# Sparse graph attention: mask search 14 tiles ahead, sort stages one step apart, other load order

### What is the reference?

```python
# N = 4096 nodes, D = 512; adj is 0/1, an entry is one with probability 0.000977 (about 4 per row)
h = relu(layernorm(x))
q = h @ Wq.T + bq;  k = key @ Wk.T + bk;  v = value @ Wv.T + bv
scores = (q @ k.T) / sqrt(N) * adj
scores = where(abs(scores) < 1e-5, -1e9, scores)
prob = softmax(scores)
out = x + (prob @ v) @ Wm.T + bm
```

### What does the change do?

`AHEAD` becomes 14. Thirteen tiles (`FIRST`) are searched ahead of the loop, the fourteenth's search is finished in step 0. The steps in which a group is sorted move with `rank_step_of(g)` from 4, 12, 20 to 2, 10, 18; the scatters come one step after that, the load of the sorted records two steps after it and ahead of the step's store and gathers. The four weights are loaded one at a time between masks 1 to 5, the bias columns get a semaphore of their own, and VectorE's first work waits for that alone. Value chunk i waits for the words of tile i + 4 instead of i + 1, and TensorE makes the product of the output weights before it sums value chunks.

```diff
--- before.py
+++ after.py
@@ -31,7 +31,8 @@
 RING = 24
 X_RING = 7
 DIAGS = 12
-AHEAD = 12
+FIRST = 13
+AHEAD = 14
 VECTOR_SLOTS = 2
 LATE_VECTOR_SLOTS = 16
 
@@ -196,6 +197,7 @@
         p_value_sum = p_out
 
         mask_in = [sem(f"mask_in{b}") for b in range(2)]
+        bias_in = sem("bias_in")
         weights_in = sem("weights_in")
         late_weights_in = sem("late_weights_in")
         values_in = [sem(f"values_in{i}") for i in range(J)]
@@ -437,17 +439,22 @@
                     sp.wait_ge(mask_checked, t - 1)
                 sp.dma_start(mask[t % 2][:, :], adj[bass.ts(t, P), :]).then_inc(mask_in[t % 2], 16)
 
+            def load_weight(name, src, arrived):
+                sp.dma_start(raw[name], src.rearrange("(k p) n -> p k n", p=P)).then_inc(arrived, 16)
+
             load_mask(0)
             for i, src in enumerate((bq, bk, bv)):
-                sp.dma_start(bias_cols[:, i, :], src).then_inc(weights_in, 16)
-            for name, src in (("wq", wq), ("wk", wk)):
-                sp.dma_start(raw[name], src.rearrange("(k p) n -> p k n", p=P)).then_inc(weights_in, 16)
+                sp.dma_start(bias_cols[:, i, :], src).then_inc(bias_in, 16)
             load_mask(1)
-            sp.dma_start(raw["wv"], wv.rearrange("(k p) n -> p k n", p=P)).then_inc(late_weights_in, 16)
+            load_weight("wq", wq, weights_in)
             load_mask(2)
-            sp.dma_start(raw["wmT"], wmT.rearrange("(k p) n -> p k n", p=P)).then_inc(late_weights_in, 16)
+            load_weight("wk", wk, weights_in)
+            load_mask(3)
+            load_weight("wv", wv, late_weights_in)
+            load_mask(4)
+            load_weight("wmT", wmT, late_weights_in)
             sp.dma_start(bm_wide[:, :], bm.partition_broadcast(P)).then_inc(late_weights_in, 16)
-            for t in range(3, T):
+            for t in range(5, T):
                 load_mask(t)
             for b in range(X_RING):
                 sp.wait_ge(out_stored[b], 16 * len(range(b, T, X_RING)))
@@ -544,7 +551,7 @@
                     nc.gpsimd.tensor_tensor(rstd[:, j:j + 1], var_eps[:, j:j + 1], half[:, :], ALU.pow).then_inc(rstd_made, 1)
 
             def load_values(i):
-                pool.wait_ge(words_made, i + 1)
+                pool.wait_ge(words_made, i + 4)
                 if i >= 4:
                     pool.wait_ge(values_summed, i - 3)
                 nc.gpsimd.dma_start(value_chunk[i % 4], kv[i * W:(i + 1) * W, D:2 * D].rearrange("(k p) n -> p k n", p=P)
@@ -566,15 +573,15 @@
             gather(1)
             for j in range(T):
                 make_rstd(j + 1)
+                for g in range(1, GROUPS):
+                    if j == rank_step_of(g) + 2:
+                        load_sorted(g)
                 store_out(j - 3)
                 gather_x(j + 3)
                 for g in range(1, GROUPS):
-                    if j == rank_step_of(g):
+                    if j == rank_step_of(g) + 1:
                         scatter_records(g)
                 gather(j + 2)
-                for g in range(1, GROUPS):
-                    if j == rank_step_of(g):
-                        load_sorted(g)
             store_out(T - 3)
             store_out(T - 2)
             store_out(T - 1)
@@ -648,19 +655,20 @@
                                          scale=weight[j % 2][:, s:s + 1]).then_inc(diag_made, 1)
 
             act.wait_ge(consts_made, 1)
-            for t in range(AHEAD - 1):
+            for t in range(FIRST):
                 make_words(t)
                 count_nonzero(t)
-            make_h(0, AHEAD - 1)
+            make_h(0, FIRST)
             turn_h(0)
-            make_words(AHEAD - 1)
-            make_h(1, AHEAD - 1)
-            count_nonzero(AHEAD - 1)
-            make_words(AHEAD)
+            make_words(FIRST)
+            make_h(1, FIRST)
+            count_nonzero(FIRST)
             for j in range(T):
                 turn_h(j + 1)
                 make_h(j + 2, j + AHEAD)
                 exponentials(j)
+                if j == 0:
+                    make_words(AHEAD)
                 count_nonzero(j + AHEAD)
                 turn_ctx(j - 1)
                 diagonals(j)
@@ -879,7 +887,7 @@
 
             nc.vector.memset(ring[:, BLANK:VALUES, :], 0.0).then_inc(ring_blanked, 1)
             dve.wait_ge(consts_made, 1)
-            dve.wait_ge(weights_in, 16 * 5)
+            dve.wait_ge(bias_in, 16 * 3)
             for i, b in enumerate((0, 2)):
                 for c in range(C):
                     nc.vector.tensor_scalar(wide[i][:, c * P:(c + 1) * P], ones[:, :], bias_cols[:, b, c:c + 1], None,
@@ -887,13 +895,13 @@
             for t in range(GROUP):
                 search(t)
                 decode(t)
-                if t == 3:
+                if t == 4:
                     read_scores_weights()
             classify(0)
             read_totals(0)
             make_place(0)
             read_out_weights()
-            for t in range(GROUP, AHEAD):
+            for t in range(GROUP, FIRST):
                 search(t)
                 decode(t)
             find_used(0)
@@ -911,6 +919,9 @@
                         read_totals(g)
                 read_out(j - 2)
                 add_tail(j - 1)
+                if j == 0:
+                    search(FIRST)
+                    decode(FIRST)
                 search(j + AHEAD)
                 make_weights(j)
                 for g in range(1, GROUPS):
@@ -1018,7 +1029,8 @@
                 last.then_inc(values_summed, 1)
 
             pe.wait_ge(consts_made, 1)
-            pe.wait_ge(weights_in, 16 * 5)
+            pe.wait_ge(bias_in, 16 * 3)
+            pe.wait_ge(weights_in, 16 * 2)
             product_of("wq", "wk", False)
             pe.wait_ge(wide_made, 2 * C)
             spread_bias(0, "wk")
@@ -1030,15 +1042,15 @@
                 last = nc.tensor.matmul(p_shift[:, C:C + 1], wide[0][:, k * P:(k + 1) * P], bias_cols[:, 1, k:k + 1],
                                         start=(k == 0), stop=(k == C - 1))
             last.then_inc(products, 1)
-            for i in range(4):
-                sum_values(i)
             pe.wait_ge(late_weights_in, 48)
             product_of("wv", "wmT", True)
             pe.wait_ge(products_read, C + 1)
             spread_bias(1, "wmT").then_inc(products, 1)
+            for i in range(2):
+                sum_values(i)
             sum_totals(0)
             sum_ranks(0)
-            for i in range(4, J):
+            for i in range(2, J):
                 sum_values(i)
             pe.wait_ge(values_summed, J)
             pe.sem_inc(products, 1)
```

### What did one profiled run look like?

How to read it: one execution, slowest core, us unless ns; L and a number is a source line. 1 busy time by engine, 2 the same in 40 slices (tenths; PEclk the granted TensorE clock), 3 DMA queues, 4 the chain that set the end, 5 groups by cost and what they waited for, 6 DMA issues and landing times. The chain is left out here.

```text
span 643.5 us, 6199 instructions
## 1 busy us (share of the span) xinstructions
PE 490.3 (76%) x1456; PEld 248.7 (39%) x1472; DVE 443.8 (69%) x1530; ACT 390.8 (61%) x580; POOL 324.6 (50%) x366
## 2 busy tenths in 40 slices
PE   1989582458899938998999388979996992649970
PEld 0454241224445424444454234444543551324530
DVE  5548587399939766899497659994845557788730
ACT  4679885798679838886789279967322431113210
POOL 2000043776370847766607577656177775584110
PEclk9989977679799878888999779979996997679996
DMA  9999988999874559998855699985125873574000
GB/s 342 397 391 381 382 297 267 347 400 362 300 273 184 202 174 364 427 371 312 294 197 207 221 362 415 370 290 167 63 69 179 294 263 99 171 225 159 33 34 18
DMA packets 42343, 165.77 MB, mean 258 GB/s; under 512 B 12710, under 2 KB 13222, under 8 KB 38208
## 3 DMA queue, kind: packets, MB, share of 16 engines
q0 software_dynamic: 35008, 93.77, 42.1%
q1 hardware_dynamic: 7296, 71.57, 28.9%
HBM read 185.10 MB, written 8.67 MB: 301 GB/s over the span
## 5 line engine op out<-in xcount | busy, mean ns | idle before, releaser
L500 POOL DMA_INDIRECT ring<-in_kv,sorted_record x184 | 189.6, 1031 | 96.1 <-issue 48.7
L973 PE MATMUL bank<-w_out,ctxT 128*128 128x512 f32 x256 | 142.5, 709 | 28.2 <-ACT ctxT L626 28.1
L593 ACT ACTIVATE words<-mask,one_bias 128x4096 uint8<-128x4096 f32 x32 | 118.4, 3700 | 16.4 <-DMA mask<-in_adj 16.4
L949 PE MATMUL bank<-w_scores,hT 128*128 128x512 f32 x256 | 119.4, 611 | 10.6 <-ACT hT L621 10.6
L750 DVE CUSTOM_DVE_ANT_0 product<-ring,q_t 128x512 f32<-128x512 f32 x184 | 116.8, 694 | 9.2 <-DMA ring<-in_kv,sorted_record 8.3
L600 ACT ACTIVATE sign_junk<-mask 128x4096 uint8<-128x4096 uint32 x32 | 115.2, 3601 | 0.0
L986 PE MATMUL bank<-ring,diag 128*128 128x512 f32 x198 | 90.4, 593 | 0.3 <-ACT diag L647 0.3
L973 PEld LDWEIGHTS bank<-w_out,ctxT 128*128 128x128 f32 x256 | 55.3, 227 | 90.2 <-issue 62.6
L949 PEld LDWEIGHTS bank<-w_scores,hT 128*128 128x128 f32 x256 | 48.4, 195 | 74.2 <-issue 53.8
L678 DVE MAX8 cand<-words 128x8 uint32<-128x256 uint32 x128 | 44.8, 412 | 37.8 <-ACT words L593 37.8
L536 POOL DMA_INDIRECT records<-record,place x32 | 33.3, 1041 | 62.9 <-DVE place L726 54.4
(11 more groups left out here) (123 smaller groups left out, 636.2 us busy)
## 6 DMA issues: line engine op xcount, KB each, us to landing
mask<-in_adj SPq DMA_DIRECT2D x32, 2048.0 KB, 9.8
ring<-in_kv POOLq DMA_DIRECT2D x8, 1024.0 KB, 8.4
ring<-in_kv,sorted_record POOLq DMA_INDIRECT x184, 6.2
ring<-in_wq SPq DMA_DIRECT2D x1, 1024.0 KB, 8.6
ring<-in_wk SPq DMA_DIRECT2D x1, 1024.0 KB, 10.7
ring<-in_wv SPq DMA_DIRECT2D x1, 1024.0 KB, 18.6
ring<-in_wmT SPq DMA_DIRECT2D x1, 1024.0 KB, 17.2
records<-record,place POOLq DMA_INDIRECT x32
```

The source lines that it names most:

```text
L500: nc.gpsimd.indirect_dma_start(out=ring[:, position, :], out_offset=None, in_=kv, in_offset=bass.IndirectOffsetOnAxis(ap=sorted_record[:, ...
L593: nc.scalar.activation(words[t % 2][:, :].bitcast(U8), mask[t % 2][:, :], ACT.Relu, scale=EXACT, bias=one_bias[:, :], accum_out=ones_sum[: ...
L949: nc.tensor.matmul(p_proj[j % 2][:, :], hT[:, c, :], w_scores[:, c, :], start=(c == 0), stop=(c == C - 1))
L973: nc.tensor.matmul(p_out[:, :], ctxT[:, c, :], w_out[:, c, :], start=(c == 0), stop=False)
```

### How fast was the old version?

| what | us |
|---|---|
| median of 3 runs | 648.08 |
| the profiled execution's time, its span | 645.25, 643.5 |
| TensorE busy (PE) | 490.3 (76%) |
| VectorE busy (DVE) | 443.8 (69%) |
| ScalarE busy (ACT) | 390.8 (61%) |
| GpSimd busy (POOL) | 324.6 (50%) |
| ScalarE's mask passes, mean of one: words, count | 3.700, 3.601 |
| a product on VectorE, a tail slot on VectorE, mean | 0.694, 0.743 |
| DMA | 165.77 MB, mean 258 GB/s |

### What happened to the run time?

New time over old: 0.9538, so faster.

The changed kernel takes 619.73 us (617.09 to 620.0, 4 runs) against 649.13 us for the kernel before beside it; the ratio is 0.9538, with a 95% interval of 0.9497 to 0.958. It is faster by 29 us; the forecast was 623 us in a range of 606 to 642.

The account below looks back on a forecast made before the run. The prediction held that nothing bounds the loop throughout (TensorE busy 76% of the span), with stalls where a new group has just been sorted. 648.1 - 30 (borders) - 11 (passes) + 8 (prologue) + 8 (tail) = 623 us, range 606 to 642.

Parts of the forecast that it names:

- Three borders at 10 us each, 30 us: At three group borders in the loop, both GpSimd waits should go and x be gathered early: about 10 us saved each.
- Three mask passes off ScalarE in the loop, 11 us: Searching two more tiles before the loop takes three mask passes of 3.7 us off ScalarE in it: 11 us saved.
- The prologue, 8 us: Ahead of the loop, the last value chunk waits for tile 11's words, scatters behind it; first x about 8 us later.
- The longer tail in step 18, 8 us: VectorE adds step 18's weighted values for a sixteen-slot tile; TensorE waits, 8 us lost, half of 17.1 us seen before.
- The forecast of faster: Whole kernel: the change makes it faster, chance 0.86, against 0.06 for the same and 0.08 for slower.

### Why was the prediction right, and where its terms were off?

**The main cause: the sort of a group now runs two steps earlier, so ScalarE no longer stands at the group borders.** Before, GpSimd waited 15.90 us for the places of the next group, scattered the records, waited for them to come back, and gathered the next x only then; ScalarE lost about 10 us at each border. Gathers that needed no new place stood behind the wait too: VectorE waited 4.26 us for key and value rows of the old group. After, the four steps of the first border take 47.1 us instead of 61.2 with nearly the same work on ScalarE, 45.5 us, and ScalarE's waits for x fall from 58.8 to 19.1 us in all. With the sort put back as it was, all its stages together in its old steps, and everything else kept, the kernel took 660.33 us, slower than before; with the sort in the early steps but its stages together in one, 626.15 us; as changed, 619.73. So the earlier steps are worth 34 us (660.33 - 626.15), and a step of its own for each stage about another 6 (626.15 - 619.73, from two sets of runs in which the kernel before took 650.64 and 649.13). The earlier steps need the deeper search: the last tile of group 1 is searched in step 1 now, and with the old depth in step 3, so that its sort could not have begun in step 2.

**Three borders at 10 us each, 30 us: right in kind, too small.** They gave 14.1, 14.0 and 7.1 us, 35 us together. The wait of ScalarE, 9.82 us at the first border, was taken for the whole loss. It isn't: ScalarE also waited 4.4 us for TensorE's transposes there, and waits 0.9 after. TensorE's granted clock was 0.86 of full speed in those four steps and is 0.99 now, and at the lower level the eight products ahead of these transposes took 5.35 and 5.55 us where they took 3.70 at full speed in the same steps. At the third border, where the masks are done, less could be won: TensorE is busy there for 42.6 of the 43.1 us that are left.

**Three mask passes off ScalarE in the loop, 11 us: wrong.** Two more tiles are searched ahead of the loop, and the loop got next to nothing for it. In the kernel with the sort in its old steps, which keeps the deeper search, the 31 steps from the first to the last take 486.5 us against 480.4 before, in one profiled execution of each; by the medians the loop is about 1 us shorter, less than the runs scatter. Steps 18 and 19, which search no more, do get shorter, by 4.6 us in the changed kernel; but step 0, which now holds the work on two tiles, got 4.2 us longer. The mistake was to take ScalarE's busy time off the sum as if ScalarE set the pace of the loop throughout; it was busy for 61% of the span.

**The prologue, 8 us: right in cause, a little small.** The forecast was that the last value chunk, which now waits for the words of the eleventh tile, would hold up the first scatters behind it, with those words at 95 us. They were made at about 99 (a pass of 3.71 us from 95.21); the chunk went out at 99.30 and the first scatter at 100.36, 13.4 us later than before. The first x came 11.3 us later, where 8 was forecast, and the loop starts 9.2 us later. With the scatters moved ahead of that one chunk the loop started 7.7 us sooner and the kernel took 613.97 us, so most of the delay was the order of GpSimd's queue and not the two more tiles.

The records' way out and back is part of that delay: after its last scatter GpSimd waited 6.44 us before it could issue the load, and 3.00 more for the load itself. The Trainium skill, "DMA: Bandwidth & Descriptors", section "Two DMAs through the same engine are not ordered", says that a transfer which reads what an earlier one wrote has to be issued after a wait on the earlier one's semaphore, on the same queue too. No run here leaves the wait out, so the rule itself was not tried. This trace shows what the wait costs when nothing is put between; after the first border's scatters, where three gathers lie between, the load was issued with no idle time.

**The longer tail in step 18, 8 us: wrong.** Step 18 handles a tile of sixteen edge slots, and steps 18 and 19 now weigh nearly all their slots on VectorE (the tail) instead of TensorE. In the one such step of the kernel before, TensorE had waited 17.1 us, and half of that was charged. That wait was for something else: it ended with the six-slot tail of the tile before, which came late on VectorE behind sixteen products. The wait for a sixteen-slot tile's own tail was 8.35 us before, and it is 8.35 us at the new place too, so the charge came near it by luck. But it was no loss: with the old rule put back the kernel took 620.96 us, no different, since TensorE then weighs thirteen slots more (12.18 us against 1.02) while VectorE stands for 11.62. The mistake was to price a wait without asking what the waiting engine was spared.

**The sum.** -30 (borders) - 11 (passes) + 8 (prologue) + 8 (tail) = -25 was forecast; by the profiled executions it was -35.2 at the borders, -4.6 in steps 18 and 19, +9.2 ahead of the loop, +4.2 in step 0, and +1.4 in the rest. That is -25 as well, but the profiled execution of the kernel before took 645.25 us, less than its median of 649.13; by the medians it was -29. The forecast of faster rested on the right wait. Its size was in good part luck: 5 us too little at the borders, 11 us for passes that gained next to nothing, and 8 us for a tail that cost none largely cancelled.

What the new order of the weights and masks is worth by itself was not tried.

### What carries over to other kernels?

When several engines pass a result around (a sort, a scatter, a load, a gather), look in the timeline for the engine that issues the gathers: a wait at the head of its queue delays everything behind it, also what doesn't need the result. Start the chain early enough that each wait is over when the queue reaches it. A deeper look-ahead was worth next to nothing here for the work that it moved out of the loop; it paid because it let that chain start earlier. Before charging work that moves between engines, look which tile a wait belongs to, and count what the other engine is spared in the same step.

### What did the runs show of the hardware?

TensorE's granted clock fell where a chain of other engines made it stand. In the same four steps, with nearly the same matmuls, it was 0.86 of full speed on average where ScalarE stood about 10 us for x (the kernel before, and the kernel with the sort put back into its old steps) and 0.99 in the changed kernel. In the kernel before TensorE had stood since about 229 us for VectorE's tail; while it stood, the clock fell to its lower level, half of full speed, and remained there for nearly all of the stretch from 232 to 246 us (a row of the table of engines). The eight products with the output weights took 3.70 us ahead of that and 5.55 in it (TensorE's timeline):

```profile
232.00:246.00 14.00, 6.55 (x17) 4.32 (x18) 10.66 (x42) 10.89 (x15) 11.28 (x12) 0.51 0.64 196
```

```profile
205.66 3.70 PE L973 MATMUL bank<-w_out,ctxT 128*128 128x512 f32 x8
...
234.75 1.12 PE L964 MATMUL bank<-ident,ctx_t 128*128 128x128 f32 x4 [5.80 <-DVE ctx_t L809]
...
242.06 5.55 PE L973 MATMUL bank<-w_out,ctxT 128*128 128x512 f32 x8 [4.70 <-ACT ctxT L626]
```

So the stall cost the matmuls behind it time as well. Not every fall has such a stall ahead of it: in the same four steps the clock was at its lower level for another 3 us from about 218.5, behind a pause of TensorE of 1.3 us.
